# Moving an evacuation, an activation and a dense layer inside one step of a fused attention and mixture-of-experts kernel

## The chip, the core and the metric

The kernel runs on one core of a Trainium2 chip. The metric is the device time of one execution in microseconds. A core has TensorE (PE: matrix products into PSUM, with its weight loads listed apart as PEld), VectorE (DVE), ScalarE (ACT), GpSimd (POOL) and SyncE (SP, whose queue issues nearly all DMAs here). Each engine runs its own instructions in the order in which they are written; semaphores tie the engines together, and an instruction whose wait is not met holds everything behind it on its engine.

## The reference, cut to what matters

The input is x of 16 batches, 512 rows and 256 features. All arithmetic is float32.

```
x = x + layernorm(attention(layernorm(x)))     # 16 heads of 16, block-sparse over 8 blocks of 64 rows
x = x + layernorm(ffn(layernorm(x)))
ffn(z):
  xn     = layernorm(z) * gamma + beta
  abel   = gelu(xn @ abel_w + abel_b)           # exact gelu
  logits = xn @ gate_w + gate_b                 # 8 experts, the best 2, softmax over the two
  moe    = sum over the 2 experts of weight * (gelu(xn @ ew1 + eb1) @ ew2 + eb2)
  moe    = moe @ expm(gens[0]) @ expm(gens[1]) @ expm(gens[2])
  gate   = sigmoid(concat(abel, moe) @ gc_w + gc_b)
  out    = z + abel * (1 - gate) + moe * gate
```

The change touches only the first stage: the attention, the layer norms around it, the dense `abel` layer with the gate logits, and the routing of the rows.

## The kernel before, in words

There are three stages in a row: `front` (attention, dense layer, routing), `experts` (the rows sorted by expert) and `last` (gate and output). The change lies in `front` alone.

`front` runs 19 steps `s`, in software-pipelined form. In step `s`, batch `s` is projected to q, k and v and its row maxima are found; batch `s-1` goes through its attention (scores, exp, product with v); batch `s-2` has its context normalised and added to x; batch `s-3` goes through the dense layer and the routing. So steps 3 to 15 contain all four kinds of work, steps 0 to 2 lack the later kinds, and steps 16 to 18 the earlier ones. `here(s, lag)` says whether batch `s - lag` exists. There is no planner: the order on each engine is that of its own `step` function.

A step begins with four projections (`project`, L685; q and k in two halves), which ACT and DVE turn into three bfloat16 parts (`first_part` L911 on ACT, `parts` L1088 on DVE, `second_part` L919 on ACT, `third_part` L1372 on POOL). SP stores each of the four results to DRAM (`put`, L526) and reads it back in another layout in six pieces (`restack`, L530), which the maxima need. Between the projections PE transposes the context of batch `s-2` (`turn_ctx`, L758, four pieces), which DVE normalises (`finish_a`, L1125), and then the normalised input `z` of batch `s-3` (`turn_z`, L772).

Then come 12 "quads" q = 0 to 11. In each, four score units (n = 0 to 3) go to two PSUM banks in turn: score unit u must wait until the exp of unit u-2 has read its bank. ACT takes the exps in order (L949). At n = 1 PE also runs the product with v of the quad before (`pv_quad`). Into this frame other work is set: the v projections in quads 0 and 1 (`project_v`, evacuated by `values`, L1097), the two last pieces of `turn_ctx` in quads 0 and 1, the dense layer in quads 1 and 2 (`ABEL_AT`, L104; `dense` on PE L782 and on DVE L1143), and from quad 3 (`B_FROM`) on the 64 maximum units (`max_unit` on PE L708, `maximum` on DVE L1105), about seven to a quad. `route` on DVE (L1150) picks the best two experts; it stands after the quad `max(ABEL_AT)`.

Four PSUM banks `work[0..3]` serve the projections, z, v, the dense layer and the maxima in turn. `USES` lists for every step who takes a bank in which order; `use` makes PE wait until the last user's reader has freed it, `full` makes the reader wait for PE, `freed` waits for the reader. A maximum unit of kind t uses bank t. The dense product j uses bank j, and the v projections use banks 2 and 3.

At the end of a step PE transposes the maxima (`turn_max`, L721); ACT (`first_max`, L923) and DVE (`second_max`, L1111) split them in two bfloat16 rows, and SP copies these into the stacks with two DMAs (L597). The first score of the next step waits for them (L733).

The exact gelu of batch `s-3` (`abel`, L959) stands at the end of ACT's step `s`, followed by a one-column exp on a tile called `warm` (L1012), ahead of `first_max` and the last `evac_ctx`. The transposed z is evacuated with gamma and beta by DVE (`evac_z`, L1116), right after the four `parts`.

## Time and profile before

| what | value |
|---|---|
| median of three runs | 1899.89 us (1899.08 to 1900.64) |
| profiled execution, own time | 1899.89 us |
| its span | 1898.1 us |
| PE busy | 1572.6 us, 83% of the span |
| DVE busy | 1247.2 us, 66% |
| ACT busy | 902.9 us, 48% |
| POOL busy | 706.7 us, 37% |

The times are read in this way: the median is what is compared; the span is from the first to the last instruction of the one profiled execution. The steps of `front` can be told in the trace by `turn_max`, which occurs once in each of steps 0 to 15, at 106.5, 170.1, 235.6, 306.7, 373.4, 443.0, 509.7, 579.2, 644.4, 715.7, 780.6, 850.2, 916.8, 986.3, 1052.9 and 1122.6 us. Step 10 is thus the stretch from 715.7 to 780.6 us. `front` ends at about 1255 us, `experts` follows to about 1790 us, and `last` takes the rest. The granted clock of PE is given as a share of its full 2.4 GHz.

### The profile page before, as it was taken

To read this page: it belongs to the slowest core of one execution; us is meant where nothing else is said; L and a number is where in the kernel's file an instruction comes from. 1 tells how busy PE (TensorE), PEld (TensorE's weight loads), DVE (VectorE), ACT (ScalarE), POOL (GpSimd) and SP (SyncE) were. 2 spreads that over 40 slices of the span, in tenths; PEclk is the share of its full clock that TensorE was granted. 3 is DMA by queue.
4 is the path that set the end of the run, shared out by engine and by line. 5 is a ranking of instruction groups with operands and counts; after the bars stand their busy time and mean duration, and the time that the engine had idled before them with its cause. 6 is when DMAs were issued, how large, how long until landed. Compare 5 with 4: busy or idle time off the path is not lost. (4 is left out here: it accounts for less than half of the span.)

```text
span 1898.1 us, 33342 instructions
## 1 busy us (share of the span) xinstructions
PE 1572.6 (83%) x10429; PEld 1070.8 (56%) x10430; DVE 1247.2 (66%) x3665; ACT 902.9 (48%) x1769; POOL 706.7 (37%) x716
## 2 busy tenths in 40 slices
PE   3988898888888888889888888749999999999700
PEld 1534455454455455545445545548888888888600
DVE  5656767877777787777778673426565555655377
ACT  1145656755756656666666656213333332323234
POOL 0011224324423423432433333414444444445458
PEclk9899999999999999999999999869999999999955
DMA  3331343353244245325424422755655656656387
GB/s 95 111 112 43 93 134 103 102 161 124 96 147 155 88 126 159 111 93 162 131 70 157 143 69 90 245 157 99 145 125 116 142 105 141 134 104 123 45 287 245
DMA packets 184011, 241.46 MB, mean 127 GB/s; under 512 B 23048, under 2 KB 154512, under 8 KB 183760
## 3 DMA queue, kind: packets, MB, share of 16 engines
q1 hardware_dynamic: 157008, 203.57, 33.6%
q0 software_dynamic: 26880, 36.33, 11.5%
q8 instruction: 67, 1.10, 0.3%
q14 instruction: 56, 0.46, 0.1%
HBM read 133.40 MB, written 105.91 MB: 126 GB/s over the span
## 5 line engine op out<-in xcount | busy, mean ns | idle before, releaser
L949 ACT ACTIVATE pexp<-scT 128x512 f32<-128x512 f32 x768 | 439.8, 600 | 322.2 <-PE scT L736 313.3
L1109 DVE TENSOR_REDUCE mx<-work 128x1 f32<-128x320 f32 (+2 forms) x1024 | 492.1, 549 | 48.5 <-PE work L716 46.1
L1599 POOL DMA_INDIRECT y_rows<-rows_add,row_of x144 | 226.8, 1575 | 296.1 <-DMA y_rows<-rows_add,row_of 211.3
L716 PE MATMUL work<-w 126*128 126x320 bf16 (+4 forms) x1280 | 265.1, 299 | 42.9 <-DVE mx L1109 33.6
L736 PE MATMUL scT<-w 128*128 128x192 bf16 (+3 forms) x1536 | 271.7, 275 | 28.2 <-ACT pexp L949 27.3
L1631 PE MATMUL h_ps<-inT,w1c 128*128 128x256 f32 x1152 | 263.6, 382 | 2.4 <-DVE inT L1683 2.4
L1644 PE MATMUL o_ps<-w,hT 128*128 x1152 | 260.4, 379 | 0.0
L1631 PEld LDWEIGHTS h_ps<-inT,w1c 128*128 128x128 f32 x1152 | 220.6, 192 | 33.8 <-issue 3.3
L1574 ACT ACTIVATE rows_add<-rows_out,row_share 128x257 f32<-128x257 f32 x144 | 65.6, 503 | 355.4 <-DVE rows_out L1699 281.7
L1644 PEld LDWEIGHTS o_ps<-w,hT 128*128 128x128 f32 x1152 | 213.4, 190 | 26.1
L736 PEld LDWEIGHTS scT<-w 128*128 128x128 bf16 x1536 | 122.8, 97 | 169.9 <-ACT pexp L949 111.2
L1395 POOL DMA_INDIRECT z_rows<-z,to_row x128 | 125.4, 979 | 224.8 <-DVE to_row L1213 106.0
L716 PEld LDWEIGHTS work<-w 126*128 126x128 bf16 x1280 | 111.3, 97 | 140.4 <-DVE mx L1109 85.9
L1374 POOL TENSOR_TENSOR split<-resid,split 128x512 bf16<-128x512 f32 x64 | 73.4, 1158 | 233.3 <-ACT split L921 233.3
L1692 DVE TENSOR_TENSOR rows_out<-o_ps,b 128x512 f32<-128x512 f32 x72 | 49.9, 693 | 158.3 <-PE o_ps L1644 145.2
L1382 POOL TENSOR_TENSOR x<-x,ctxn 128x256 f32<-128x256 f32 x64 | 46.2, 726 | 236.5 <-ACT ctxn L940 206.5
L1566 ACT ACTIVATE hT<-h_ps,b1c 128x256 f32<-128x256 f32 x288 | 112.2, 464 | 38.9 <-PE h_ps L1631 38.9
L693 PE MATMUL work<-xnT,wqkv 128*128 128x512 f32 x256 | 128.8, 652 | 0.7 <-ACT xnT L909 0.7
L753 PE MATMUL pv<-pexp,vaug 128*32 128x192 f32 (+3 forms) x1536 | 104.0, 389 | 1.4 <-ACT pexp L949 0.9
L753 PE MATMUL pv<-pexp,b 128*32 128x192 f32 (+3 forms) x1536 | 103.5, 387 | 0.0
L1093 DVE SCALAR_TENSOR_TENSOR resid<-work,bqk_sb,split 128x512 f32<-128x512 f32 x64 | 48.1, 751 | 74.3 <-ACT split L916 54.9
L1683 DVE TENSOR_SCALAR inT<-in_ps,affine 128x256 f32<-128x256 f32 x144 | 71.5, 538 | 24.4 <-PE in_ps L1620 24.2
(174 smaller groups left out, 2115.3 us busy)
## 6 DMA issues: line engine op xcount, KB each, us to landing
w<-split_spill SPq DMA_DIRECT2D x384, 128.0 KB, 2.9
split_spill<-split SPq DMA_DIRECT2D x64, 384.0 KB, 3.0
rows_in<-z_rows SPq DMA_DIRECT2D x72, 265.0 KB, 5.7
y_rows<-pre SPq DMA_DIRECT2D x16, 514.0 KB
y<-y_rows SPq DMA_DIRECT2D x16, 514.0 KB, 7.0
x_rows<-x SPq DMA_DIRECT2D x16, 512.0 KB, 2.6
abel_rows<-pre SPq DMA_DIRECT2D x16, 512.0 KB
abel_in<-abel_rows SPq DMA_DIRECT2D x16, 512.0 KB
```

The costliest lines, as they stand in the source:

```text
L693: ins = nc.tensor.matmul(work[w][:, :], wqkv[:, k, col:col + P], xnT[:, k, :], start=(k == 0), stop=(k == KC - 1))
L716: ins = nc.tensor.matmul(work[t][:, at:at + hi - lo], tile(qst[par][0:K_SCORE, h, :], t), kst[par][0:K_SCORE, h, lo:hi], start=True, stop= ...
L736: ins = nc.tensor.matmul(scT[n % 2][:, at:at + hi - lo], tile(kst[par][0:K_EXP, h, :], t), qst[par][0:K_EXP, h, lo:hi], start=True, stop=True)
L753: ins = nc.tensor.matmul(pv[32 * n:32 * n + 32, lo:hi], vaug[par][:, t, h, :], pexp[:, (q * GROUP + n) % NPB, at:at + hi - lo], start=(c = ...
L949: nc.scalar.activation(pexp[:, (q * GROUP + n) % NPB, :], scT[n % 2][:, :], ACT.Exp, scale=DH ** -0.5).then_inc(s_exp, 1)
L1109: nc.vector.reduce_max(mx[:, c:c + 1], work[t][:, 0:n], AX_X).then_inc(w_free[t], 1)
L1374: nc.gpsimd.tensor_tensor(split[:, m, 2, :], resid[:, m % 2, :], split[:, m, 1, :], ALU.subtract).then_inc(s_split, 1)
L1395: pool.indirect_dma_start(kept.z_rows, bass.IndirectOffsetOnAxis(ap=idx, axis=0), zb[bp][:, j, :], None).then_inc(g_scat[bp], 16)
L1566: nc.scalar.activation(hT[par][:, f, :], h_ps[par][:, f * RT:(f + 1) * RT], ACT.Gelu, bias=b1c[par][:, f:f + 1]).then_inc(e_hT, 1)
L1599: pool.indirect_dma_start(kept.y_rows, bass.IndirectOffsetOnAxis(ap=row_of[n][:, r:r + 1], axis=0), rows_add[n % 2][:, r, :], None, comput ...
L1631: ins = nc.tensor.matmul(h_ps[par][:, f * RT:(f + 1) * RT], w1c[par][:, k, f * P:(f + 1) * P], inT[par][:, k, :], start=(k == 0), stop=(k ...
L1644: ins = nc.tensor.matmul(o_ps[par][:, r * D:(r + 1) * D], hT[par][:, f, r * P:(r + 1) * P], w2[:, bass.ds(e, 1), f, :].rearrange("p o d -> ...
```

## The change

Eight edits are made together, all in `front`.

1. The dense layer moves from quads 1 and 2 to quads 2 and 3, on PE and on DVE, and `route` with it to after quad 3.
2. The last two pieces of `turn_ctx` move from quads 0 and 1 to quads 1 and 2.
3. `evac_z` moves from DVE to ACT, between the last `second_part` and the first exp.
4. The gelu moves from the end of ACT's step to the start of the next one; the exp on `warm` is dropped. The last gelu follows the steps.
5. On DVE, both `values` now stand after the last `finish_a`.
6. SP loads the next x at the start of the step instead of after the last restack.
7. On SP, restack 1 now stands between put 2 and put 3; restacks 2 and 3 follow put 3.
8. The columns of `mx` are ordered by t and then head, and the two maximum rows are copied with eight DMAs of 16 pieces each instead of two of 64.

```diff
-ABEL_AT = {1: (0, 1), 2: (2, 3)}
+ABEL_AT = {2: (0, 1), 3: (2, 3)}
...
             def step(s, par, i):                      # SP
                 if here(s, 0):
+                    if not isinstance(s, int) or s + 2 < B:
+
+                        sp.wait_ge(s_bn, (s + 1) * NTOK)
+                        sp.wait_ge(s_xn, (s + 1) * NTOK)
+                        plain(sp)
+                        load_x(sp, xin[par], s + 2, s_xin[par])
+
                     wait(sp, s_sc, (s - 1) * UNITS)
...
                     put(s, par, 2)
+                    restack(s, par, 1)
                     put(s, par, 3)
-                    for m in range(1, 4):
-                        restack(s, par, m)
-                    if s + 2 < B:
-                        sp.wait_ge(s_bn, (s + 1) * NTOK)
-                        sp.wait_ge(s_xn, (s + 1) * NTOK)
-                        plain(sp)
-                        load_x(sp, xin[par], s + 2, s_xin[par])
+                    restack(s, par, 2)
+                    restack(s, par, 3)
...
                     freed(sp, s, 0, "turn")
-                    for part in range(N_MAX):
-                        r = MAX_ROW + part
-                        sp.dma_start(qst[par][r:r + 1, :, :].rearrange("o h (t c) -> o (h t) c", c=P),
-                                     mrow[:, part, :]).then_inc(s_mrow, 16)
+                    for t in range(NT):
+                        for part in range(N_MAX):
+                            r = MAX_ROW + part
+                            sp.dma_start(qst[par][r:r + 1, :, t * P:(t + 1) * P],
+                                         mrow[t * HEADS:(t + 1) * HEADS, part, :]).then_inc(s_mrow, 16)
...
-                        if n == 2 and finish and q in (0, 1):      # PE
-                            turn_ctx(s - 2, q + 2)
+                        if n == 2 and finish and q in (1, 2):
+                            turn_ctx(s - 2, q + 1)
...
+            def evac_z(s, b, k):                      # ACT
+                w = Z_BANK[k]
+                full(act, s, w, "z")
+                if k == 0 and (not isinstance(b, int) or b > 0):
+                    for j in range(NTOK):
+                        full(act, s - 1, j, "abel")
+                nc.scalar.activation(zT[:, k, :], work[w][:, :], ACT.Identity, scale=kept.affine[:, 0, k:k + 1],
+                                     bias=kept.affine[:, 1, k:k + 1]).then_inc(w_free[w], 1)
...
+                if here(s, 4):                        # ACT, step
+                    abel(s - 4, par)
                 if proj:
                     first_part(s, 0)
...
+                if routes:
+                    for k in range(KC):
+                        evac_z(s, s - 3, k)
...
-                if routes:
-                    abel(s - 3, 1 - par)
-                    if attend and s < B:
-                        nc.scalar.activation(warm[:, :], kept.neg_half[:, 0:1], ACT.Exp)
...
-                if routes:                            # DVE, step
-                    for k in range(KC):
-                        evac_z(s, s - 3, k)
-                if proj:
-                    values(s, par, 0)
                 if finish:
                     finish_a(s - 2, 2)
...
-                if proj:
-                    values(s, par, 1)
                 if finish:
                     finish_a(s - 2, 3)
+                if proj:
+                    for n in range(2):
+                        values(s, par, n)
```

On ACT, at the start of step 10, the rows before are these (`pre` is the tile of the gelu, `split` that of the three parts, `pexp` that of the exps):

```order
L949 ACTIVATE pexp<-scT 128x512 x4
L962 ACT_TABLE_LOAD
L962 ACTIVATE pre<-pre 128x4x257
L1012 ACT_TABLE_LOAD
L1012 ACTIVATE warm<-neg_half 128x1
L926 CAST mrow<-work 64x128
L957 COPY ctxT<-pv 128x512
L916 ACTIVATE split<-work,bqk_sb 128x512 x2
```

and in the changed kernel these:

```order
L960 COPY ctxT<-pv 128x512
L974 ACT_TABLE_LOAD
L974 ACTIVATE pre<-pre 128x4x257
L919 ACTIVATE split<-work,bqk_sb 128x512 x2
L924 CAST split<-resid 128x512
L919 ACTIVATE split<-work,bqk_sb 128x512
L924 CAST split<-resid 128x512
L919 ACTIVATE split<-work,bqk_sb 128x512
L924 CAST split<-resid 128x512 x2
L968 ACTIVATE zT<-work,affine 128x512 x2
L952 ACT_TABLE_LOAD
L952 ACTIVATE pexp<-scT 128x512 x16
```

The second table load of a step now stands right ahead of the first exp, and two evacuations of z stand ahead of it.

On DVE, between the third `finish_a` and the maxima of step 10, the rows before are these (`vaug` is written by `values`, `pre` by the dense layer's evacuation, `mx` by the maxima; the rows from `best` on are `route`):

```order
L1037 BN_STATS stat<-xin 128x6 x4
L1041 BN_AGGR mv<-stat 128x2 x4
L1099 TENSOR_TENSOR vaug<-work,bv_sb 128x32x16
L1129 RECIPROCAL rden<-turn 128x16
L1135 TENSOR_TENSOR ctxn<-turn,rden 128x256
L1138 BN_STATS cstat<-ctxn 128x6
L1141 BN_AGGR cmv<-cstat 128x2
L1046 SCALAR_TENSOR_TENSOR ctx_shift<-cmv,crstd 128x4
L1046 SCALAR_TENSOR_TENSOR x_shift<-mv,rstd 128x4
L1148 TENSOR_TENSOR pre<-work,bias_ab 128x265 x4
L1155 MAX best<-pre 128x8 x4
```

and in the changed kernel these:

```order
L1133 RECIPROCAL rden<-turn 128x16
L1139 TENSOR_TENSOR ctxn<-turn,rden 128x256
L1142 BN_STATS cstat<-ctxn 128x6
L1145 BN_AGGR cmv<-cstat 128x2
L1112 TENSOR_TENSOR vaug<-work,bv_sb 128x32x16 x2
L1059 SCALAR_TENSOR_TENSOR ctx_shift<-cmv,crstd 128x4
L1059 SCALAR_TENSOR_TENSOR x_shift<-mv,rstd 128x4
L1152 TENSOR_TENSOR pre<-work,bias_ab 128x265 x2
L1122 TENSOR_REDUCE mx<-work 128x1 x7
L1152 TENSOR_TENSOR pre<-work,bias_ab 128x265 x2
L1159 MAX best<-pre 128x8 x4
```

Both `values` now follow the last `finish_a`, and the first seven maxima stand between the two halves of the dense layer's evacuation, ahead of `route`.

On PE, from the end of quad 3 of step 10, the changed kernel has these rows (`wab` is the dense layer, `mx`'s products are those into `work` from `w`):

```order
L739 MATMUL scT<-w 128x512
L719 MATMUL work<-w 128x384
L792 MATMUL work<-wab,zT 128x265 x4
L739 MATMUL scT<-w 128x320
L739 MATMUL scT<-w 128x192
```

The second half of the dense layer now stands behind the first seven maximum units instead of ahead of them.

## Rows read from the trace of the kernel before

**Rows 1.** The page: the span of the profiled execution.

```profile
span 1898.1 us, 33342 instructions
```

**Rows 2.** Windows (start:end, us; busy PE, PEld, DVE, ACT, POOL; clock; DMA), whole steps.

```profile
715.70:780.60 64.90, 56.61 (x466) 32.10 (x467) 50.47 (x143) 43.47 (x80) 24.53 (x27) 1.00 0.41 132
...
850.20:916.80 66.60, 58.26 (x467) 32.87 (x467) 50.59 (x143) 43.52 (x80) 24.58 (x27) 0.97 0.40 128
```

**Rows 3.** Windows: four microseconds around the end of an earlier step.

```profile
644.00:648.00 4.00, 3.61 (x29) 1.74 (x30) 0.31 (x2) 3.33 (x6) 3.45 (x3) 0.75 0.00 0
```

**Rows 4.** Windows: inside step 10, before the maxima and from the fifth quad on.

```profile
726.60:740.10 13.50, 13.03 (x90) 9.16 (x89) 9.03 (x28) 6.85 (x13) 3.98 (x6) 1.00 0.75 238
...
744.50:780.60 36.10, 30.10 (x287) 16.02 (x287) 32.51 (x82) 27.25 (x52) 14.36 (x16) 1.00 0.33 105
```

**Rows 5.** Timeline (start, us, operation, idle before): ACT and SP, start of step 10.

```profile
714.16 1.28 ACT L962 ACT_TABLE_LOAD   x1
715.45 1.06 ACT L962 ACTIVATE pre<-pre 128x1028 f32<-128x1028 f32 x1
...
717.94 0.24 ACT L926 CAST mrow<-work 64x128 bf16<-64x128 f32 x1
...
718.52 1.17 SPq L597 DMA_DIRECT2D w<-mrow  x2
...
726.10 0.62 ACT L921 CAST split<-resid 128x512 bf16<-128x512 f32 x1 [0.41 <-DVE resid L1093]
...
727.03 1.09 ACT L949 ACTIVATE pexp<-scT 128x512 f32<-128x512 f32 x2 [0.31 <-PE scT L736]
```

**Rows 6.** Waits (engine line waited for: us, times, longest), 726.6 to 740.1.

```profile
PE scT L736 <- ACT pexp L949: 0.5, 1, 0.5
```

**Rows 7.** Timeline: PE, first three quads of step 10 and first maximum unit.

```profile
728.99 0.60 PE L768 MATMUL turn<-ident_sb,ctxT 128*128 128x128 f32 x4
...
730.73 1.06 PE L703 MATMUL work<-wqkv,xnT 128*128 128x256 f32 x4
...
738.29 1.98 PE L789 MATMUL work<-wab,zT 128*128 128x265 f32 x8
...
740.55 0.68 PE L716 MATMUL work<-w 126*128 126x320 bf16 x3
```

**Rows 8.** Timeline: DVE between the projections and the maxima of step 10.

```profile
727.49 1.53 DVE L1122 TENSOR_SCALAR zT<-work,affine 128x512 f32<-128x512 f32 x2
...
731.17 1.37 DVE L1037 BATCH_NORM_STATS2 stat<-xin 128x6 f32<-128x256 f32 x4
...
734.03 0.69 DVE L1099 TENSOR_TENSOR b<-work,bv_sb 128x512 f32<-128x512 f32 x1 [1.00 <-PE work L703]
...
734.64 0.25 DVE L1129 RECIPROCAL rden<-turn 128x16 f32<-128x16 f32 x1
...
735.91 0.18 DVE L1141 BATCH_NORM_AGGREGATE cmv<-cstat 128x2 f32<-128x6 f32 x1
...
737.64 0.16 DVE L1046 SCALAR_TENSOR_TENSOR ctx_shift<-cmv,crstd 128x4 f32<-128x4 f32 x1 [1.55 <-POOL crstd L1367]
...
737.79 0.77 DVE L1148 TENSOR_TENSOR pre<-work,bias_ab 128x265 f32<-128x265 f32 x2
...
740.67 0.36 DVE L1155 MAX8 best<-pre 128x8 f32<-128x8 f32 x4
...
742.89 6.86 DVE L1109 TENSOR_REDUCE mx<-work 128x1 f32<-128x320 f32 x14
```

**Rows 9.** Waits of PE, 740.1 to 744.5.

```profile
PE work L716 <- DVE mx L1109: 1.0, 2, 0.7
```

**Rows 10.** Waits of DVE, 744.5 to 780.7.

```profile
DVE mx L1109 <- PE work L716: 2.8, 6, 0.8
```

**Rows 11.** Timeline: ACT at the start of step 16, PE in step 17.

```profile
1130.80 3.41 ACT L949 ACTIVATE pexp<-scT 128x512 f32<-128x512 f32 x6 [5.27 <-PE scT L736]
...
1180.28 0.66 PE L768 MATMUL turn<-ident_sb,ctxT 128*128 128x128 f32 x4 [1.44 <-DVE ctxn L1135]
```

More of the change, by code:

```diff
@@ L255, in front @@
         mx = sb("mx", [P, NT * HEADS])
-        warm = sb("warm", [P, 1])
         mrow = sb("mrow", [NT * HEADS, N_MAX, P], BF16)
@@ L732, in score_unit @@
                 if q == 0 and n == 0:
-                    pe.wait_ge(s_mrow, (b + 1) * N_MAX * 16)
+                    pe.wait_ge(s_mrow, (b + 1) * NT * N_MAX * 16)
                 wait(pe, s_exp, u - 1)
@@ L924, in first_max @@
                 full(act, b, 0, "turn")
-                wait(act, s_mrow, b * N_MAX * 16)
+                wait(act, s_mrow, b * NT * N_MAX * 16)
                 nc.scalar.copy(mrow[:, 0, :], work[0][0:NT * HEADS, 0:P]).then_inc(s_m1, 1)
@@ L1023, in _ @@
             steps(act, step)
+            abel(B - 1, (B - 1) % 2)
             full(act, B + 2, 2, "eb2")
@@ L1107, in maximum @@
                 n = sum(hi - lo for lo, hi in MEETS[t])
-                c = h * NT + t
+                c = t * HEADS + h
                 nc.vector.reduce_max(mx[:, c:c + 1], work[t][:, 0:n], AX_X).then_inc(w_free[t], 1)
@@ L1114, in second_max @@
                                         ALU.subtract).then_inc(w_free[0], 1)
-            def evac_z(s, b, k):
-                w = Z_BANK[k]
-                full(dve, s, w, "z")
-                if k == 0 and (not isinstance(b, int) or b > 0):
-                    for j in range(NTOK):
-                        full(dve, s - 1, j, "abel")
-                nc.vector.tensor_scalar(zT[:, k, :], work[w][:, :], kept.affine[:, 0, k:k + 1],
-                                        kept.affine[:, 1, k:k + 1], ALU.mult, ALU.add).then_inc(w_free[w], 1)
             def finish_a(b, j):
```

## The prediction

> **What bounds the kernel now.** I read the page first, for the span of 1898.1 us [rows 1]; the execution itself took 1899.89 us, which is also the median of the three runs, so the sum below is made against 1899.9. Then I read the windows of whole steps: step 10 lasts 64.9 us with PE busy for 56.6, step 12 lasts 66.6 us with 58.3 [rows 2]. The reader is to see that PE is busy for seven eighths of a step and no other engine for more than 78%, so a step is mostly PE's own row of instructions plus the places where PE is held.
>
> Next come the windows inside step 10. From 726.6 to 740.1 us, quads 0 to 2, PE is busy for 13.03 of 13.5 us and DVE for 9.0 only. From 744.5 us on, quads 4 to 11, PE is busy for 30.1 of 36.1 us and DVE for 32.5 [rows 4]. In the first stretch PE alone sets the pace; its one wait is 0.5 us for an exp [rows 6]. In the second, PE and DVE hold each other: DVE has 2.8 us of waits for PE in it [rows 10]. Between them lies quad 3, where DVE is late because `route` runs (740.67 to 742.89 us) and PE waits 1.0 us for it [rows 8, 9]. So work that leaves DVE ahead of 740 us gives nothing, and whatever holds PE ahead of 740 us is paid.
>
> **The exp chain at the start of a step (edits 3 and 4).** Before, the gelu and both table loads stand at the end of ACT's step: load 1.28 us at 714.16, gelu 1.06 us, a second load, and `first_max` only at 717.94. The last `second_part` starts at 726.10 and takes 0.62 us, so it ends at 726.72, and the first exp runs at 727.03 [rows 5]. Now two evacuations of z stand behind that `second_part`. No ACT row shows them. From below they cost 1.09 us, which is what two exps of 128x512 take [rows 5]; from above 1.53 us, which is the pair on DVE [rows 8]. I take 1.25, nearer to ACT's own row. The exp table is loaded after them, 1.28 us. The first exp then starts at 726.72 + 1.25 + 1.28 = 729.25, 2.2 us late. The gelu itself (1.28 + 1.06 us) stands ahead of the first `first_part`. That one gets later by about 1 us, but the later ones wait for PE's projections, so this is hidden; if it weren't, it would cost up to 1 us more.
>
> On PE, the third score of quad 0 needs the first exp's end, now 729.85. Behind it: a score (about 0.25), the second v projection (1.06 as in [rows 7]) and the fourth score end at 731.4. The exp of that score ends at about 732.2, and the second score of quad 1 needs it. The v projection behind this score started at 730.73 [rows 7] and starts at about 732.4 now: 1.7 us late, although a piece of `turn_ctx` (0.60 us) has left quad 0. Without that move it would be 2.2.
>
> **Quads 1 to 3 (edits 1, 2 and 5).** Up to the start of quad 3 one half of the dense layer leaves (1.98 us) and one piece of `turn_ctx` comes back (0.60), so PE would reach its first maximum unit at 740.55 + 1.7 - 1.98 + 0.60 = 740.9 us [rows 7]. But this unit writes bank 0, which DVE must first have emptied of the dense layer, and DVE's chain has become long. The third `finish_a` started at 734.64 behind a piece in quad 1 that was the fourth; the third piece stands there now, 1.7 later, so it starts at 736.3 and takes 1.45 us (734.64 to 736.09) [rows 8], to 737.8. `stats` takes 1.37 us plus four small instructions, estimated at 0.4, to 739.6. The fourth `finish_a` then ends at 741.0. Two `values` of 0.69 us end at 742.4. The shift waits for POOL, 1.55 us from the last `cmv` to `ctx_shift` [rows 8], so to 742.6; both shifts take 0.15, and one dense evacuation 0.4. Bank 0 is free at about 743.1, and the first maximum unit starts 2.5 us late, not 0.3.
>
> Quad 3 before took 744.5 - 740.55 = 3.95 us from its first maximum unit to the start of quad 4 [rows 4, 7], with 1.0 us of waiting in it [rows 9]. Now that wait is gone, and the other half of the dense layer stands at its end: 743.1 + 2.95 + 1.98 = 748.0, so quad 4 starts 3.5 us late. `route` (2.2 us) hasn't disappeared: DVE ends it at about 748.5 + 2.2 = 750.7, and in quad 4 PE finds its four banks full for a moment. I take 0.2 us more, 3.7 in all.
>
> Bounds for that: DVE had done its first seven maxima at 742.89 + 7 x 0.49 = 746.3 (6.86 us for 14) [rows 8] and resumes now at 750.7, 4.4 us late. This is the upper end. Its idle time of 2.8 us in quads 4 to 11 [rows 10] can take up part, which gives 1.6 as the lower end. I stay with PE's path, because PE has only waits on DVE to give back there.
>
> **The DMAs (edits 6, 7, 8).** Two copies of the maximum rows took 1.17 us of SP at 718.52 [rows 5]; eight at 0.59 each are 4.7 us. They start about 1.7 us earlier, since `first_max` no longer stands behind gelu and loads, so the last is issued at about 721.5; the first score is at 726.6. The x load follows (five DMAs) and ends near 724.5, about 1 us after the first put could go, which delays the first restack by 1 us. Restack 1 gets that 1 us back by standing ahead of put 3. All this is hidden behind quads 0 to 2; without cover it would cost 1 us a step.
>
> **The sum.** Steps 4 to 15 have gelu, loads, z and dense together: 12 x 3.7 = 44.4 us. Step 3 has no gelu and no loads yet: 3.7 - 1.28 = 2.4. Steps 1 and 2 have no z and no dense layer: 0. In step 16 ACT waited 5.27 us for the first score [rows 11], but z's evacuations and the load now stand ahead of the first exp; `first_max` is earlier, the eight copies are slower. From 0 to 2.5, I take 1.4. In step 17 PE's wait of 1.44 us for a `finish_a` [rows 11] goes, since a quad lies between the pieces: -1.4. Together 46.8 us, which gives 1947 us. With the bounds of a step, 12 x 1.6 to 12 x 4.4, it is 1922 to 1955.
>
> **The rivals.** A, only the exps count: the banks never hold PE, and the dense half and `route` only trade places with the wait in quad 3. For it: DVE has 4.5 us of free time in quads 0 to 2 [rows 4]. Against it: this free time now lies ahead of the fourth `finish_a`, not behind it. It gives 12 x 1.7 = 20 us, so 1921, and decides if the first maximum unit of step 10 comes less than 1 us late.
>
> B, the clock falls more often. Step 12 ran at a clock of 0.97 and PE was busy 1.65 us longer in it than in the like step 10, which ran at 1.00 [rows 2]; around an earlier step's end the clock was 0.75 over four microseconds, that is, partly at 1.2 GHz [rows 3], just after the wait at `turn_max`. Of steps 4 to 15 seven ran at 1.00 (step 10 is one, the others read alike). With two more holds per step all seven could lose 1.7 us: 12 us more, 1959. The Trainium skill (TensorE: Matmul & The Clock Gate, section HAM oscillation) says that repeated gaps in PE's work throttle its clock again each time. By that rule the new holds come dearer than their length. The trace agrees in kind, with the 0.75 above.
>
> C, the other side: DVE is the bound. In quads 4 to 11 it is busy for 90% of the time [rows 4], and if its whole row in a step counted, taking 1.53 us of z off it in each of 13 steps would save 20 us: 1880. It decides if the maxima of step 10 start before 742.89. What speaks against it is that DVE waits in just the stretch from which the 1.53 us are taken, and that the first exp comes later whatever DVE does.
>
> D, all is hidden: the new order costs as much as it saves, 1900.
>
> **How the numbers follow.** Forecast 0.50, A 0.19, B 0.10, C 0.14, D 0.07. What this kernel's measurement can tell from no change is about 0.2%, or 4 us. C is the chance of faster, D that of the same, the rest is slower: 0.14, 0.07, 0.79. The range from 1910 to 1966 holds the forecast, A and B and leaves C and D out; the forecast's own range is 1934 to 1955.
>
> **What would show it.** In the changed profile: a table load directly ahead of the first exp of each step and that exp about 11.3 + 2.2 us after `turn_max` (now 727.03 - 715.7); a PE wait of 1.5 to 2 us for `pexp` in quad 0; the first maximum unit 2.5 us later in the step than now, waiting for `pre` or `values`; the dense evacuations ahead of `route` ending near 33 us into the step; steps 4 to 15 longer by 3.7 us each, step 2 not. I would be wrong if the exp is late and the step is not (then quads 4 to 11 absorb it), or if steps 1 and 2 change too, which would point at the restacks or the eight copies.

## The result, and the profile after

The changed kernel takes 1975.63 us (median of 4 runs, 1973.47 to 1976.94), the kernel before took 1899.49 us beside it (4 runs, 1895.58 to 1900.64). The ratio is 1.0404, with a 95% interval of 1.0385 to 1.0422: 76 us slower. The forecast was 47 us slower with an upper end of 1966, so the sign was right, and the size was wrong beyond its range.

The page of the kernel after begins like this:

```profile
span 1977.9 us, 33425 instructions
PE 1598.2 (81%) x10429; PEld 1074.0 (54%) x10430; DVE 1217.5 (62%) x3633; ACT 930.2 (47%) x1788; POOL 706.5 (36%) x716
```

This execution took 1979.73 us and isn't among the four of the median. Its span is 79.8 us longer than in [rows 1], while the medians differ by 76.1; the account below is of the two profiled executions. PE executes the same 10429 matmuls. DVE is busy for 30 us less than before (1247.2 us then), so relief of DVE bought nothing.

I cut both traces at the transpose of `turn_max` (12 of these 15 steps, 4 to 15, hold all of the change). Even steps after took 72.2 to 73.4 us, odd ones 75.1 to 77.9. Here are one even and one odd step of after and an odd one of before (columns: start:end, us; busy PE, PEld, DVE, ACT, POOL with counts; granted clock; DMA share; GB/s). Of after:

```profile
752.50:824.60 72.10, 59.18 (x466) 32.50 (x466) 48.88 (x141) 45.15 (x80) 24.49 (x27) 0.98 0.36 119
824.60:899.80 75.20, 62.03 (x479) 35.09 (x479) 50.61 (x144) 44.00 (x77) 24.66 (x27) 1.00 0.35 113
```

Of before:

```profile
780.60:850.20 69.60, 61.06 (x479) 35.30 (x479) 52.27 (x146) 42.39 (x77) 24.63 (x27) 1.00 0.38 123
```

The odd step at a clock of 1.00 grew from 69.6 to 75.2 us, by 5.6, and PE's busy time in it only by 1.0. So the step is longer by waits. The even step, 72.1 us at 0.98, stands against 66.6 at 0.97 [rows 2]: 5.5 again. The whole account of the 79.8 us:

| part | us |
|---|---|
| steps 4 to 15 at equal clock, 12 x 5.6 | 67.2 |
| steps 4 to 15, lower clock in more of them (78.4 measured less 67.2) | 11.2 |
| steps 1 to 3 (+0.2, -1.9, +2.5) | 0.8 |
| before the first `turn_max` (104.28 against 106.47) | -2.2 |
| after the last one (778.3 against 775.5) | +2.8 |

The sum is 79.8.

**Where the 5.6 us of a step arise.** Timeline of the start of the attention in step 11 of after, ACT and PE (start, us, operation, idle before it):

```profile
835.58 0.59 PE L739 MATMUL scT<-w 128*128 128x512 bf16 x2
835.59 1.45 ACT L968 ACTIVATE zT<-work,affine 128x512 f32<-128x512 f32 x2
837.05 1.28 ACT L952 ACT_TABLE_LOAD   x1
838.35 1.68 ACT L952 ACTIVATE pexp<-scT 128x512 f32<-128x512 f32 x3
839.00 0.39 PE L739 MATMUL scT<-w 128*128 128x512 bf16 x1 [1.96 <-ACT pexp L952]
```

Before answers in [rows 5, 6]. The first score runs 10.9 us after `turn_max` in both. Then ACT first empties both halves of z (1.45 us, close to the 1.53 of DVE that the forecast had as its upper end), loads the exp table (1.28), and exps begin 13.7 us after `turn_max`, not 11.35: 2.4 us late. PE has written two score tiles, has no third, and stands for 1.96 us. The exp starts 1.30 us after the start of the load, as it does before in [rows 5] for the gelu (1.29). The Trainium skill (ScalarE: Activation LUTs, section What ACT_TABLE_LOAD costs) adds a pipeline drain of about 1.38 us to each load and comes to 2.66. Here the next activation starts right behind the load, so the trace doesn't bear the drain out; with it the first exp would have come near 15 us after `turn_max`.

Quads 2 to 4 of the same step, DVE and PE; before answers in [rows 7 to 9]:

```profile
849.63 1.25 DVE L1112 TENSOR_TENSOR vaug<-work,bv_sb 128x512 f32<-128x512 f32 x2
851.26 0.16 DVE L1059 SCALAR_TENSOR_TENSOR ctx_shift<-cmv,crstd 128x4 f32<-128x4 f32 x1 [0.38 <-POOL crstd L1367]
851.41 0.77 DVE L1152 TENSOR_TENSOR pre<-work,bias_ab 128x265 f32<-128x265 f32 x2
851.99 0.80 PE L719 MATMUL work<-w 126*128 126x320 bf16 x3 [1.35 <-DVE pre L1152]
852.32 1.55 DVE L1122 TENSOR_REDUCE mx<-work 128x1 f32<-128x320 f32 x3
856.30 2.06 PE L792 MATMUL work<-wab,zT 128*128 128x265 f32 x8 [1.31 <-DVE mx L1122]
858.20 0.60 PE L739 MATMUL scT<-w 128*128 128x320 bf16 x4
858.75 0.36 DVE L1159 MAX8 best<-pre 128x8 f32<-128x8 f32 x4
860.98 3.33 DVE L1122 TENSOR_REDUCE mx<-work 128x1 f32<-128x320 f32 x7
```

The first maximum unit starts at 851.99, 27.35 us after `turn_max` against 24.87 before: 2.5 late, as forecast, and it waits 1.35 us for the dense evacuation (`pre`) in its bank, behind `values` and the shift. The second half of the dense layer (L792), which now stands behind the maxima of quad 3, must wait 1.31 us for DVE to finish a maximum in one of its banks. Quad 4 begins at 858.20, 33.56 us after `turn_max`; before it was 28.99. That is 4.6 us late. `route` begins at 858.75, takes 2.2 us, and while it runs no bank is emptied. Another 1.0 us is lost from here on (4.6 becomes 5.6). PE's waits for DVE from quad 4 to the end of the step (columns: us, times, longest) are these in after:

```profile
PE work L729 <- DVE mx L1122: 1.8, 1, 1.8
PE work L719 <- DVE mx L1122: 1.8, 3, 1.1
PE work L651 <- DVE mx L1122: 1.8, 2, 0.9
```

and these in the like stretch of step 11 of before:

```profile
PE work L726 <- DVE mx L1109: 1.9, 1, 1.9
PE work L648 <- DVE mx L1109: 1.6, 2, 0.9
PE work L716 <- DVE mx L1109: 1.4, 2, 1.2
```

They were there already: 5.4 us against 4.9. What moved is the time at which DVE goes on with the maxima. In after it starts the eighth maximum, the first one behind `route`, at 860.98, 36.3 us into the step. In before it started the eighth 30.5 us into the step (the seventh and eighth are one row):

```profile
810.69 0.95 DVE L1109 TENSOR_REDUCE mx<-work 128x1 f32<-128x384 f32 x2
```

That is 5.8 us late, and the last of the 64 maxima is still 5.6 us late (74.3 us into the step in after, 68.7 in before). Nor does DVE use its own waits for PE to catch up. Behind the eighth maximum of step 10 of after they read

```profile
DVE mx L1122 <- PE work L719: 2.8, 6, 0.8
```

which are the figures of [rows 10]. So the 1.0 us is lost right behind `route`, and the rest of the step runs as before, 5.6 us later.

### The profile page after: what moved, and what is told of

It is laid out like the page before. It is cut to its first block and busy times, and to the rows that moved or that the text cites. A ratio compares the mean times of both kernels' runs of the same rounds, so it can differ in the third digit from the quotient of the medians.

```text
span 1977.9 us, 33425 instructions
## 1 busy us (share of the span) xinstructions
PE 1598.2 (81%) x10429; PEld 1074.0 (54%) x10430; DVE 1217.5 (62%) x3633; ACT 930.2 (47%) x1788; POOL 706.5 (36%) x716
## 3 DMA queue, kind: packets, MB, share of 16 engines
q0 software_dynamic: 26880, 36.33, 11.1%
## 5 line engine op out<-in xcount | busy, mean ns | idle before, releaser
L739 PE MATMUL scT<-w 128*128 128x192 bf16 (+3 forms) x1536 | 275.6, 278 | 54.8 <-ACT pexp L952 53.8
L719 PE MATMUL work<-w 126*128 126x320 bf16 (+4 forms) x1280 | 265.8, 300 | 55.4 <-DVE mx L1122 25.9
L739 PEld LDWEIGHTS scT<-w 128*128 128x128 bf16 x1536 | 124.3, 98 | 205.4 <-ACT pexp L952 142.0
L719 PEld LDWEIGHTS work<-w 126*128 126x128 bf16 x1280 | 108.5, 98 | 158.7 <-DVE mx L1122 77.4
L1374 POOL TENSOR_TENSOR split<-resid,split 128x512 bf16<-128x512 f32 x64 | 73.4, 1158 | 238.2 <-ACT split L924 238.2
L1133 DVE RECIPROCAL rden<-turn 128x16 f32<-128x16 f32 x64 | 15.7, 246 | 158.3 <-PE turn L771 158.3
```

Of the source, the lines that this page charges most:

```text
L719: ins = nc.tensor.matmul(work[t][:, at:at + hi - lo], tile(qst[par][0:K_SCORE, h, :], t), kst[par][0:K_SCORE, h, lo:hi], start=True, stop= ...
L739: ins = nc.tensor.matmul(scT[n % 2][:, at:at + hi - lo], tile(kst[par][0:K_EXP, h, :], t), qst[par][0:K_EXP, h, lo:hi], start=True, stop=True)
L1374: nc.gpsimd.tensor_tensor(split[:, m, 2, :], resid[:, m % 2, :], split[:, m, 1, :], ALU.subtract).then_inc(s_split, 1)
```

## The experiments

In all kernels the clock differs from step to step, so beside the total I compare steps that ran at the same granted clock. Line numbers move a little between kernels (the scores stand at L735, L736, L738 or L739, the maximum units at L716 or L719, the dense layer at L789 or L792).

**Three parts of the change, each alone.** First ACT's side, edits 3 and 4 (`evac_z` leaves DVE):

```diff
+                if here(s, 4):
+                    abel(s - 4, par)
                 if proj:
                     first_part(s, 0)
...
+                if routes:
+                    for k in range(KC):
+                        evac_z(s, s - 3, k)
...
-                if routes:
-                    abel(s - 3, 1 - par)
-                    if attend and s < B:
-                        nc.scalar.activation(warm[:, :], kept.neg_half[:, 0:1], ACT.Exp)
```

> The kernel before with edits 3 and 4 alone: z is evacuated on ACT, the gelu stands at the start of ACT's step, no exp on warm. Theory 1 (the late first exp is one of two holds and is paid in full wherever it occurs): the first exp comes 2.4 us late in steps 4 to 15 as in the changed kernel, PE loses 2.2 us a step since no piece of turn_ctx has left quad 0, so 12 x 2.2 = 26 us plus 2 for steps 3 and 16: 1928 us, with up to 10 us more if the clock falls in more steps. Rival (the order of the dense layer and the routing explains the whole 76 us and the exps are absorbed): under 1906 us.

Measured: 1928.5 us (1922.05 to 1933.6), ratio 1.0174 (1.014 to 1.0208), against 1896.09 (13 runs) for before in the same comparison, which is that of the next two parts and e4 too: 32 us. A step at a clock of 1.00:

```profile
516.60:588.30 71.70, 61.22 (x478) 35.18 (x478) 50.74 (x144) 43.72 (x77) 24.63 (x27) 1.00 0.37 119
```

71.7 us against 69.6, so 2.1 us a step; its first exp comes 13.70 us after `turn_max`, and PE's waits at the start of a step hold the row

```profile
PE scT L735 <- ACT pexp L948: 2.4, 2, 2.0
```

The late exp costs 12 x 2.1 = 25 us, and 7 us are clock and the ends of the program.

Then the order on PE and DVE, edits 1, 2 and 5 (each of the two `values` stood ahead of a `finish_a`):

```diff
-ABEL_AT = {1: (0, 1), 2: (2, 3)}
+ABEL_AT = {2: (0, 1), 3: (2, 3)}
...
-                        if n == 2 and finish and q in (0, 1):
-                            turn_ctx(s - 2, q + 2)
+                        if n == 2 and finish and q in (1, 2):
+                            turn_ctx(s - 2, q + 1)
...
+                    finish_a(s - 2, 3)
+                if proj:
+                    for n in range(2):
+                        values(s, par, n)
```

> The kernel before with edits 1, 2 and 5 alone: the dense layer and the routing a quad later, the context pieces a quad later, values behind the last finish_a. Theory 1: the rest of the 5.6 us by which a step grew without the clock, that is 5.6 - 1.7 = 3.9 us in each of steps 3 to 15, so 13 x 3.9 = 51 us: 1950 us. The second half of the dense layer waits about 1.3 us for a maximum in its bank here too. Rival (the exps explain most, the order only passes a delay on): at most 1 us a step, 1913 us or less.

Measured: 1949.69 us (1947.33 to 1951.51), ratio 1.0289 (1.0269 to 1.031): 54 us. The first row is a step at a clock of 1.00, the others its waits of PE in quads 2 to 4 (us, times, longest):

```profile
528.20:601.30 73.10, 61.85 (x479) 35.17 (x479) 52.20 (x146) 42.66 (x77) 24.72 (x27) 1.00 0.36 117
...
PE work L716 <- DVE pre L1148: 1.4, 1, 1.4
PE work L789 <- DVE mx L1109: 1.3, 1, 1.3
```

3.5 us a step (73.1 against 69.6), 42 us in steps 4 to 15 and 3.5 in step 3 (74.6 against 71.2, both at 0.98), which has a dense layer too. In the profiled execution steps 4 to 15 grew by 48 us, so 6 more are clock; the ends hold the rest. Both waits that the kernel after has around quad 3 are here without any late exp. The two parts add up at equal clock: 2.1 + 3.5 = 5.6. In both, too, the delay of DVE's eighth maximum is what the step grows by: it comes 2.1 us late in e1 and 3.7 in e2. The totals don't add (32 + 54 is more than 76), since a step can lose its clock only once.

Third, SP's side, edits 6, 7 and 8:

```diff
+                    restack(s, par, 1)
                     put(s, par, 3)
-                    for m in range(1, 4):
-                        restack(s, par, m)
...
-                    for part in range(N_MAX):
-                        r = MAX_ROW + part
+                    for t in range(NT):
+                        for part in range(N_MAX):
+                            r = MAX_ROW + part
```

> The kernel before with edits 6, 7 and 8 alone: x loaded at the start of the step, restack 1 ahead of put 3, eight copies of the maximum rows. Theory 1: hidden in steps 3 to 15; step 2 gets about 2 us shorter (it waited 1.3 us for a restack before, and did not in the changed kernel), step 16 up to 2.5 us longer since its first score waits for the copies: 1897 to 1901 us. Rival (the eight copies and the x load hold the first put and so the maxima): 1 us a step, 1915 us.

Measured: 1895.77 us (10 runs, 1893.08 to 1899.55), ratio 0.9999 (0.9986 to 1.0011). Hidden in the steps. Only in step 16 of the loop, where the score comes soon after the maxima, are the eight copies seen (timeline, SP's queue and PE):

```profile
1123.01 5.02 SPq L599 DMA_DIRECT2D w<-mrow  x8
1129.19 0.61 PE L738 MATMUL scT<-w 128*128 128x512 bf16 x2 [1.24 <-DMA w<-mrow]
```

PE waits 1.24 us for them. The part behind the last `turn_max` is 2.0 us longer than before, but its length differs by as much between kernels that leave these copies alone (775.5 us in before, 774.2 in e1, 777.3 in e7), so only the 1.24 can be put to the copies. In the kernel after this part is 2.8 us longer, and the copies don't hold its first score, since `first_max` is earlier there. PE stands for the late exp instead:

```profile
1209.48 0.88 PE L739 MATMUL scT<-w 128*128 128x512 bf16 x2 [1.94 <-ACT pexp L952]
```

**Edit 1 alone.** Only the line of `ABEL_AT` above.

> The kernel before with edit 1 alone: the dense layer a quad later, the routing behind quad 3. Edits 1, 2 and 5 together cost 3.5 us a step. Theory (most of that comes from the pieces of turn_ctx and values, which put DVE's chain in front of bank 0, and edit 1 alone only lets the second dense half wait for a maximum and puts the routing among the maxima): 1 to 1.5 us a step, 13 steps, 1909 to 1916 us. Rival (the placement of the dense layer and the routing is the whole cost): 3.5 us a step, 1941 us.

Measured: 1930.9 us (1926.94 to 1936.88), ratio 1.0173 (1.0147 to 1.0199) against 1898.42 (7 runs) for before in this comparison, which is that of e5, e6 and e9 too: 32 us, and 15 to 22 more than expected. A step and PE's waits in quads 3 and 4:

```profile
728.40:795.30 66.90, 56.82 (x462) 31.99 (x467) 50.68 (x143) 43.57 (x80) 24.54 (x27) 1.00 0.40 128
...
PE work L789 <- DVE mx L1109: 1.3, 1, 1.3
PE work L716 <- DVE mx L1109: 0.5, 1, 0.5
```

66.9 us against 64.9: 2.0 a step, although the first maximum unit is 1.2 us earlier than before. So the place of the dense half costs by itself. Of e2's 3.5 us, 2.0 are edit 1, and by difference 1.5 are edits 2 and 5 on top of it; these two were not run by themselves.

**The missed term, taken back.** In the kernel after, all four dense pieces go to quad 2, ahead of the maxima; the late exps stay.

```diff
-ABEL_AT = {2: (0, 1), 3: (2, 3)}
+ABEL_AT = {2: (0, 1, 2, 3)}
```

> The changed kernel with the whole dense layer in quad 2, and so the routing on DVE ahead of all maxima instead of behind the first seven. Theory (what the forecast missed per step is that the second dense half and the routing stand among the maxima: PE waits 1.3 us for a maximum ahead of that half, and DVE resumes the maxima only 5.7 us later than before): about 2.3 us a step come back in 13 steps, 30 us: 1942 to 1950 us. Rival (PE pays the same dense products wherever they stand, and the delay is set by the exps and by bank 0 alone): within 5 us of the changed kernel, 1970 us or more.

Measured: 1935.53 us (1931.63 to 1938.73), ratio to before 1.0187 (1.0158 to 1.0215; before 1898.89 in 10 runs, as for e11, e12 and e13): 40 us less than the kernel after, and 6 less than the lowest time expected. A step at 1.00, and its timeline where the maxima begin:

```profile
518.20:590.90 72.70, 61.23 (x474) 35.12 (x479) 50.36 (x144) 43.81 (x77) 24.59 (x27) 1.00 0.37 117
...
546.25 0.68 PE L719 MATMUL work<-w 126*128 126x320 bf16 x3
546.37 0.36 DVE L1159 MAX8 best<-pre 128x8 f32<-128x8 f32 x4
548.60 4.79 DVE L1122 TENSOR_REDUCE mx<-work 128x1 f32<-128x320 f32 x10
549.14 0.31 PE L719 MATMUL work<-w 126*128 126x320 bf16 x1 [0.75 <-DVE mx L1122]
```

`route` (MAX8 to 548.60) runs beside the first three maximum units, as it did before the change, and PE waits 0.75 us for it. The eighth maximum is 3.2 us late, not 5.8. The step takes 72.7 us, 2.4 less than the 75.1 of after: 12 x 2.4 = 29 of the 40 us; the rest is mostly clock. The term that the forecast missed is 5.6 - 3.7 = 1.9 us; undoing edit 1's split gives back this and half a microsecond more.

**The exp's delay in its parts.** Edit 3 alone (z on ACT; gelu and warm exp stay at the end of the step):

```diff
-                nc.vector.tensor_scalar(zT[:, k, :], work[w][:, :], kept.affine[:, 0, k:k + 1],
-                                        kept.affine[:, 1, k:k + 1], ALU.mult, ALU.add).then_inc(w_free[w], 1)
+                nc.scalar.activation(zT[:, k, :], work[w][:, :], ACT.Identity, scale=kept.affine[:, 0, k:k + 1],
+                                     bias=kept.affine[:, 1, k:k + 1]).then_inc(w_free[w], 1)
```

> The kernel before with edit 3 alone: z evacuated on ACT, the gelu and the exp on warm at the end of the step as before, so no table load stands ahead of the first exp. Both ACT edits together cost 2.1 us a step at an equal clock. Theory (the delays of the exps simply add): the exps are 1.1 us late, 0.8 to 1.1 us a step in 13 steps, 10 to 14 us: 1907 to 1912 us, up to 10 more if the clock falls in more steps. Rival (one table load is the whole cost): 1899 us.

Measured: 1913.57 us (1909.69 to 1914.79), ratio 1.008 (1.0055 to 1.0105). The first exp comes 12.29 us after `turn_max`, 0.94 late, and a step is 0.65 to 0.8 us longer. Edit 4 alone (gelu ahead of `first_part`, no warm exp):

```diff
+                if here(s, 4):
+                    abel(s - 4, par)
                 if proj:
                     first_part(s, 0)
...
-                if routes:
-                    abel(s - 3, 1 - par)
-                    if attend and s < B:
-                        nc.scalar.activation(warm[:, :], kept.neg_half[:, 0:1], ACT.Exp)
```

> The kernel before with edit 4 alone: gelu at the start of ACT's step, the exp table loaded right ahead of the first exp, z still evacuated on DVE. Theory (the delays add): ACT is free 0.3 us before the first score, so 1.0 us of the 1.28 us load is paid in 12 steps: 12 us, 1908 to 1912 us, up to 10 more with the clock. Rival (the load is hidden behind the wait for the score): 1899 us.

Measured: 1909.9 us (7 runs, 1902.07 to 1916.9), ratio 1.0053 (1.0025 to 1.0081). The exp is 1.00 us late, a step 0.75 to 0.8 longer. The 1.45 us of z and the 1.28 of the table load thus cost 0.7 and 0.8 when alone, 1.5 in sum, while both in one kernel cost 2.1. An obstacle alone is partly covered by time in which ACT waited for the first score anyway, and that cover is there once: the exp is 0.94 us late behind z, 1.00 behind the load, and 2.35 behind both.

In the kernel after I then took the table load out of the way but left z there, by the warm exp right behind the gelu at the start of the step:

```diff
                 if here(s, 4):
                     abel(s - 4, par)
+                    if attend and s <= B:
+                        nc.scalar.activation(warm[:, :], kept.neg_half[:, 0:1], ACT.Exp)
```

> The changed kernel with the one-column exp on warm put back, right behind the gelu at the start of ACT's step, so that the exp table is loaded ahead of the first projections' evacuation instead of ahead of the first exp. Theory (the load at the first exp is 1.28 of the 2.2 us by which the exps are late, and PE pays it): the exps come 1.3 us earlier relative to the scores, PE gets 1.2 us back in each of steps 4 to 15, 14 us in all, less up to 0.5 us a step for the later first_part: 1961 to 1968 us. Rival (the chain on DVE sets the first maximum unit anyway, so the exps' delay is hidden behind it): within 4 us of the changed kernel, 1972 to 1980.

Measured: 1954.91 us (1952.58 to 1956.11), ratio to before 1.0295 (1.0278 to 1.0312), 21 us less than after and 6 less than the lowest time expected. ACT at the start of its step and at the first exps:

```profile
744.15 1.06 ACT L975 ACTIVATE pre<-pre 128x1028 f32<-128x1028 f32 x1
745.23 1.28 ACT L991 ACT_TABLE_LOAD   x1
746.63 1.25 ACT L920 ACTIVATE split<-work,bqk_sb 128x512 bf16<-128x512 f32 x2
...
752.50 1.44 ACT L969 ACTIVATE zT<-work,affine 128x512 f32<-128x512 f32 x2
753.84 1.67 ACT L953 ACTIVATE pexp<-scT 128x512 f32<-128x512 f32 x3
```

The exps follow z without a load, but the load now delays `first_part`, and with it the scores: the last transpose of z, right ahead of the first score, starts 11.1 us after `turn_max` (752.00), not 10.4. At equal clock a step gains only 0.75 us of the 1.28. So the second thing ahead of `first_part` is not hidden, which the gelu and its own load were. The rest of the 21 us, about 12, is clock.

**The clock.** Rival B had put a price of 12 us on it. In the kernel after the start of an even step reads

```profile
752.50:760.00 7.50, 7.50 (x39) 3.75 (x40) 1.25 (x3) 4.83 (x7) 3.03 (x3) 0.77 0.06 15
...
752.47 0.27 PE L729 MATMUL work<-ident_sb,mx 128*64 128x128 f32 x1 [1.85 <-DVE mx L1122]
```

a granted clock of 0.77 over 7.5 us, partly at 1.2 GHz, just behind a wait of 1.85 us at `turn_max`. One step later the same wait leaves the clock at 1.00:

```profile
824.64:828.00 3.36, 3.36 (x30) 1.77 (x31) 0.28 (x1) 2.25 (x4) 3.06 (x3) 1.00 0.01 2
...
824.64 0.27 PE L729 MATMUL work<-ident_sb,mx 128*64 128x128 f32 x1 [1.85 <-DVE mx L1122]
```

To test whether this wait has a part in bringing the clock down, I put the last `pv` quad, which needs no maximum, ahead of `turn_max` in the kernel before:

```diff
-                if proj:
-                    turn_max(s)
                 if attend:
                     pv_quad(s - 1, 1 - par, QUADS - 1)
+                if proj:
+                    turn_max(s)
```

> The kernel before with one edit of its own: at the end of a step PE issues the last product with v ahead of the transpose of the maxima instead of behind it. Theory 1 (PE's idle 1.85 us ahead of that transpose is pure waiting for DVE, and it is what lets the clock fall): the product's 1.1 us fills the wait, 15 x 1.1 = 16 us, and if the clock falls in fewer steps up to 10 us more: 1873 to 1884 us. Rival (the start of a step is set by ACT and DVE, not by PE): 1897 us or more.

Measured: 1870.63 us (1869.71 to 1873.11), ratio 0.9873 (0.9853 to 0.9894). A step, and the new order around `turn_max`:

```profile
694.50:758.30 63.80, 56.59 (x466) 32.13 (x466) 50.49 (x143) 43.37 (x80) 24.54 (x27) 1.00 0.42 134
...
756.86 1.08 PE L753 MATMUL pv<-pexp,vaug 128*32 128x192 f32 x24 [0.36 <-ACT pexp L949]
758.35 0.27 PE L726 MATMUL work<-ident_sb,mx 128*64 128x128 f32 x1 [0.41 <-DVE mx L1109]
```

The wait is 0.41 us, a step is 1.1 us shorter at equal clock, and all of steps 2 to 15 run at 1.00, where before seven of these fourteen did not. The gain is a bit above the expected one, since every loss of clock has gone. The same swap in the kernel after:

> The changed kernel with the last product with v issued ahead of the transpose of the maxima. In the kernel before this edit took 1.1 us off each step and the granted clock read 1.00 in nearly every step. Theory (about 11 us of the 76 are clock, let down by the same wait at the end of a step): 15 x 1.1 = 16 us plus 9 to 14 us of clock, 1945 to 1951 us, with most steps at 1.00. Rival (the new holds at the start of a step let the clock down by themselves): 16 us alone, 1960 us, with the clock at 0.95 to 0.98 as it is now.

Measured: 1948.49 us (1945.15 to 1952.04), ratio to before 1.0263 (1.0244 to 1.0282), 27 us less than after: 14 x 1.1 = 15 for steps 2 to 15, the rest is mostly clock. Of steps 4 to 15 eight reach 1.00, where after has two; the other four stand in a row at 0.98. So the swap gives back most of the clock, and something else in the changed kernel still lowers it in some steps.

**Towards a better version.** Before with the swap, edit 7, and in step 15 `first_max` ahead of the gelu:

```diff
+                if s_is(s, B - 1):
+                    first_max(s)
                 if routes:
                     abel(s - 3, 1 - par)
```

> The kernel before with three edits: the last product with v ahead of the transpose of the maxima (25 us by itself), restack 1 ahead of put 3 (edit 7, which shortened step 2 by up to 2 us without the clock), and in step 15 alone first_max ahead of the gelu, since the first score of step 16 waits for the copies of the maxima (up to 2 us). If each holds: 1866 to 1869 us. Rival (the two small edits do nothing beyond the first): 1870.6.

Measured: 1871.94 us (1870.76 to 1874.0), ratio 0.9863 (0.9847 to 0.988). Not below e4's 1870.63: the two small edits bring nothing that can be measured. Then before with the swap and the whole dense layer in quad 1, so that `route` ends ahead of the maxima:

```diff
-ABEL_AT = {1: (0, 1), 2: (2, 3)}
+ABEL_AT = {1: (0, 1, 2, 3)}
```

> A version meant to be faster: the kernel before with the last product with v ahead of the transpose of the maxima (1870.6 us by itself) and with the whole dense layer in quad 1, so that the routing ends on DVE earlier. In the kernel before the routing ran until 742.89 us, 2.3 us behind the first maximum unit of step 10, and PE waited 1.0 us in quad 3. Theory (what stands on DVE between the dense layer and the first maximum is paid about one for one): the routing ends 1.2 us earlier, 13 x 1.0 = 13 us: 1856 to 1861 us. Rival (PE is the bound from quad 4 on and DVE catches up anyway): 1869 us or more.

Measured: 1868.22 us (1864.76 to 1873.8), ratio 0.984 (0.9807 to 0.9873), 7 to 12 us more than expected and only 0.8 below the rival's 1869, so the total doesn't part the two. A step is 0.55 us shorter than in e4, not over 1. PE's timeline shows what has changed:

```profile
709.85 3.77 PE L789 MATMUL work<-wab,zT 128*128 128x265 f32 x16
...
716.57 0.39 PE L736 MATMUL scT<-w 128*128 128x512 bf16 x1 [0.96 <-ACT pexp L949]
```

`route` does end earlier, and DVE starts the maxima 1.1 us earlier than in e4. But 3.77 us of dense layer in one piece leave ACT without scores; its exps are late afterwards, PE waits 0.96 us for one, and the first maximum unit comes 0.9 us later. It is still the fastest kernel of the study by its median, though its interval overlaps those of e4 and e9.

## Why the prediction was right or wrong

- What bounds the kernel: held. Work that leaves DVE gives nothing, and holds of PE are paid. DVE lost 30 us of busy time, and rival C (1880) is out.
- The first exp 2.2 us late: held, 2.4 (1.45 for z, where 1.25 was taken, and 1.28 for the load). PE's wait in quad 0 for `pexp` was foreseen as 1.5 to 2 us and is 1.96. The gelu ahead of `first_part` is hidden, as said. Rival A gave 1.7 us a step to the exps alone: e1 measures 2.1 for them, but they aren't alone.
- The first maximum unit 2.5 us late behind `pre`: held, 2.48. Rival A, which needed less than 1 us here, is out, and so is D.
- **Quad 3 and the start of quad 4, the step that failed.** The sum was "743.1 + 2.95 + 1.98 = 748.0", 3.5 us late. It took the 1.0 us of waiting out of quad 3 because `route` had left it, and didn't ask what the second dense half waits for. This half writes banks that the maximum units have just filled, and DVE takes half a microsecond for each unit: a wait of 1.3 us (856.30 in after; the same in e2 and e7). Quad 4 starts 4.6 late.
- The "0.2 us more" for `route` in quads 4 to 11: measured 1.0, all of it right behind `route`. The 2.2 us in which no bank is emptied are not made good later. The prediction had the right quantity in its bound (DVE resumes 4.4 us late) but chose PE's path because PE "has only waits on DVE to give back". DVE in fact resumes 5.8 us late; the 1.3 us of waiting that quad 3's sum lacks is missing from the 4.4 too. The lower end of 1.6 let DVE's 2.8 us of idle time take up part of the delay; it took up none, as DVE waits 2.8 us for PE in the same stretch of after. So the step lost 5.6 us, above the upper end of 4.4. e10 gives 2.4 us back and puts the cause in this place; e7 shows 2.0 us of it with nothing else changed.
- **The clock**: rival B's mechanism came true beside the forecast, not instead of it: 11.2 us of its 12 in the profiled pair. I had taken it as a separate case with a chance of 0.10. More waits came with the forecast itself, so its price belonged into the sum. The clock did not fall behind each wait, though: the same 1.85 us left it at 1.00 at 824.64.
- The DMAs in the steps: held, e3 is 0.9999. The 1 us by which the first restack could be late isn't seen.
- The ends: step 3 was +2.5 (forecast 2.4), but by luck: it ran at 1.00 and before at 0.98, so the loss of clock before hides part of what it grew by. Step 2 did not grow; it took 1.9 us less, at 0.97 against 0.95. Steps 16 and 17 were taken as 1.4 - 1.4 = 0, and the part behind the last `turn_max` came to +2.8. In step 16 the last score comes 2.1 us later than before, behind the 1.94 us of waiting for the exp; the 1.4 us that step 17 was to give back are not seen. This part differs by such amounts between other kernels too, so its account stays open.
- Two slips without weight: rival A's 12 x 1.7 gives 1920 and not 1921, and the forecast's own range starts at 1934 where its bounds of a step give 1922.

The miss adds up: 12 x 1.9 = 23 us for quads 3 to 11, 11 for the clock, 2.8 for the tail, less 2.2 at the start and 1.6 in steps 1 to 3. That is 33 us, against the 79.8 - 46.8 = 33.0 to be explained. What isn't settled is why some steps lose their clock and others don't. The swap shows that in the kernel before the loss hangs on what PE does around `turn_max`; it shortens the wait and also changes what follows it, and no run parts the two. The wait alone doesn't suffice: it is 1.85 us or more ahead of every one of steps 2 to 16 of before, and seven of steps 4 to 15 ran at 1.00. In the kernel after with the swap four steps in a row still ran at 0.98, and no run takes the other waits away one by one.

## What to carry to other kernels

When a piece moves to another place in an engine's row, ask both what it waits for there (which buffer it writes, who last filled it and who empties it) and what its consumer then stands ahead of. Here a dense half among units that share its banks cost 1.3 us of waiting, and its follow-up on the engine that empties the banks another 1.0; moved alone (e7) the two cost 2.0 us a step more than the old place.

A table load is cheap where its engine is idle and dear directly ahead of the first activation that another engine waits for. Cover is spent once: costs of 0.7 and 0.8 us became 2.1.

A wait at the end of a step is best filled with work that needs nothing of the late engine. That swap of two calls was worth 1.3% in the kernel before: 0.8% is the time of the wait (14 x 1.1 us), the rest the clock that came back with it.

## What the runs showed of the hardware

A wait of 1.85 us stood ahead of stretches at a granted clock of 0.75 to 0.77, partly at 1.2 GHz, and also ahead of stretches at 1.00. With the wait down to 0.41 us and the product with v ahead of the transpose all steps from 2 to 15 ran at 1.00, at 2.4 GHz. Of the 80 us by which the kernel after is longer, the clock took 11. What it cost in the kernel before is about 10 us, an estimate: the swap's gain of 25.5 us (1896.09 to 1870.63) less 14 x 1.1.

ACT takes 1.45 us for an Identity with scale and bias on two tiles of 128x512 out of the banks (DVE 1.53), and an activation follows 1.3 us behind the start of its table load. SP takes 0.63 us to issue one of eight small copies (5.02 for eight), where one of two larger ones took 0.59 [rows 5]: smaller copies are not cheaper to issue.
